# Self-attention heads on half the rows of TensorE each, and the cross-attention's context work merged into the output projection

### Which function is being tuned?

```python
B, N, D, NH, HD, S = 2, 1024, 256, 16, 16, 77

def self_attention(q, k, v):                     # [B, 16, 1024, 16] each
    attn = jnp.einsum('bhqd,bhkd->bhqk', q, k) * 16 ** -0.5
    attn = jax.nn.softmax(attn, axis=-1)
    out = jnp.einsum('bhqk,bhkd->bhqd', attn, v)
    return out.transpose(0, 2, 1, 3).reshape(B, N, D) @ proj_w + proj_b

def cross_attention_0(query, context, Wq, Wk, Wv, Wo):
    q = (query @ Wq.T)                           # 16 heads of 64
    k, v = context @ Wk.T, context @ Wv.T        # 4 heads of 64, repeated to 16
    attn = softmax(q k^T / 8)
    return (attn v) @ Wo.T

def cross_attention_1(query, context, w_concat): # 16 heads of 16, no projections of q, k, v
    ...

x = _layernorm(x + self_attention(...))
x = _layernorm(x + cross_attention_0(x, ctx, ...))
...
x = _layernorm(x + cross_attention_1(x, ctx, ctx, w_concat))
```

### Which lines change?

The two heads of a pair no longer stand side by side with 66 rows each: head 0 takes partitions 0 to 48 and head 1 partitions 64 to 112, with 48 rows for three products of parts (low times low is left out) and, in the column scores, one row for the maximum, which is rounded to one float32r. The order of the matmuls alternates between the two halves. The row scores of 1024 keys fill two banks and VectorE reduces them in one instruction; they are double buffered, and a pair's maxima are turned through the same buffers. The value matmuls and the turn of the output share one bank, the rows are two steps ahead, and the probabilities have six buffers in place of four. The weights of the context work are loaded in the heads' stage, and that work stands in the stage of the output projection, first its context products and then four heads ahead of each turn; ScalarE makes all its copies. In the second cross-attention ScalarE takes the next tile's exponentials before the last copy of this tile's probabilities, and no longer after it.

The diff is cut; of removed lines, those that the listing above shows are mostly left out.

```diff
-def self_attention_heads(nc, glob, scr):
+def self_attention_heads(nc, glob, w, scr):
     NQ = N // P
     NPR = B * NH // 2
     SB = 3
-    LEAD = 3
-    PB = 4
-    KR = 4 * HD + 2
-    NLD = 16 * 9
+    LEAD = 2
+    PB = 6
+    KS = 3 * HD
+    KR = KS + 1
+    NLD = 16 * 12
+    NU = 2 * NQ
     with ExitStack() as stack:
         c = Ctx(nc, stack)
-        qs = c.sb("at_qs", [KR, SB, 2, N], F32R)
-        ks = c.sb("at_ks", [KR, SB, 2, N], F32R)
-        zero = c.sb("at_zero", [2, 2, N], F32R)
+        qs = c.sb("at_qs", [P, SB, N], F32R)
+        ks = c.sb("at_ks", [P, SB, N], F32R)
+        ones = c.sb("at_ones", [1, N], F32R)
         prob = c.sb("at_prob", [P, PB, 4, 512])
...
-        mx = c.sb("at_mx", [P, SB, 2 * NQ, 2])
-        nm = c.sb("at_nm", [P, 2 * NQ])
-        nmp = c.sb("at_nmp", [2 * NQ, 2, P], F32R)
+        nm = c.sb("at_nm", [P, 2, NU])
...
-        s1 = c.ps("at_s1", [P, 3, 512])
+        s1 = c.ps("at_s1", [P, 2, 1024])
         s2 = c.ps("at_s2", [P, 3, 512])
...
+        to = pv[:].rearrange("p (c j d) -> p j c d", c=4, j=4)
...
         def ahead(i, kt):
...
+            return i + 1 + (kt + LEAD) // NQ, (kt + LEAD) % NQ
+        def order(kt):
+            return [(kt, 1, 0), (kt, 1, 1), (kt, 0, 0), (kt, 0, 1)]
...
                 def load(i):
                     q = i % SB
...
+                    for h in range(2):
+                        at, r0 = 64 * h, (2 * i + h) * HD
+                        part = [[scr["qk"][br, l, r0:r0 + HD, :] for l in range(2)] for br in range(2)]
+                        for k, l in enumerate((0, 1, 0)):
+                            sp.dma_start(qs[at + k * HD:at + (k + 1) * HD, q].bitcast(F32), part[0][l])                              .then_inc(ld[q], 16)
+                        for k, l in enumerate((0, 0, 1)):
+                            sp.dma_start(ks[at + k * HD:at + (k + 1) * HD, q].bitcast(F32), part[1][l])                              .then_inc(ld[q], 16)
                 def maxima(i):
                     q = i % SB
...
+                    sp.wait_ge(s1_done, turned_at(i) + 1)
+                    for h in range(2):
+                        sp.dma_start(qs[64 * h + KS:64 * h + KR, q].bitcast(F32)
+                                     .rearrange("a (q r) -> a q r", r=P), nmp[h * NQ:(h + 1) * NQ, i % 2].bitcast(F32))\
                           .then_inc(mrow[q], 16)
...
+                load(0)
+                sp.wait_ge(const_ready, 1)
+                for q in range(SB):
+                    for h in range(2):
+                        sp.dma_start(ks[64 * h + KS:64 * h + KR, q].bitcast(F32), ones[:].bitcast(F32))\
+                          .then_inc(one_rows, 16)
+                for i in range(1, SB):
                     load(i)
                 maxima(0)
...
+                for dst, name in zip(glob["e_weights"], ("ctxT", "WkT", "WvT", "WqR", "WoR")):
+                    sp.dma_start(dst[:], w[name].rearrange("(k p) n -> p k n", p=P)).then_inc(glob["e_w_loaded"], 16)
...
+                def score_rows(a, u, kh):
+                    q, n = a % SB, place(a, u)
+                    qt, at = u // 2, 64 * (u % 2)
+                    if u == 0 and kh == 0:
+                        pe.wait_ge(ld[q], NLD * (a // SB + 1))
+                    if kh == 0 and n >= 2:
+                        pe.wait_ge(s1_done, n - 1)
+                    mm = pe.matmul(s1[:, n % 2, kh * 512:kh * 512 + 512], qs[at:at + KS, q, qt * P:qt * P + P],
+                                   ks[at:at + KS, q, kh * 512:kh * 512 + 512], start=True, stop=True)
+                    if kh:
+                        mm.then_inc(s1_ready, 1)
...
+                def score_cols(i, m, kt, h, qh):
+                    q, n = i % SB, 32 * i + 4 * kt + m
+                    at = 64 * h
+                    if kt == 0 and m == 0:
                         pe.wait_ge(mrow[q], 32 * (i // SB + 1))
                     if n >= 3:
                         pe.wait_ge(p_ready, n - 2)
...
                 def values(i, kt):
                     pe.wait_ge(p_ready, 32 * i + 4 * kt + 4)
                     if kt == 0 and i:
...
+                        pe.wait_ge(to_done, i)
                     for j in range(4):
...
+                        mm = pe.matmul(pv[32 * j:32 * j + HD + 1, :], V[:, 2 * i + j // 2, kt], prob[:, (NQ * i + kt) % PB, j],
                                        start=kt == 0, stop=kt == NQ - 1)
                     mm.then_inc(pv_ready, 1)
...
+                def half_step(a, u, between=()):
+                    cols = list(between)
+                    for kh in range(2):
+                        if a < NPR:
+                            score_rows(a, u, kh)
+                        if cols:
+                            score_cols(*cols.pop(0))
+                    if u == 1 and 0 < a <= NPR:
+                        turn_maxima(a - 1)
+                pe.wait_ge(const_ready, 1)
+                for u in range(NU):
+                    half_step(0, u)
+                for u in range(2 * LEAD):
+                    half_step(1, u)
+                pe.wait_ge(one_rows, 16 * 2 * SB)
+                weigh_at = {7: 0, 8: 1, 10: 2, 11: 3, 13: 4, 14: 5, 16: 6, 17: 7}
                 for i in range(NPR):
                     for kt in range(NQ):
...
+                        a, ch = ahead(i, kt)
+                        cols = [(i, m, *x) for m, x in enumerate(order(kt))]
+                        for r in range(2):
+                            half_step(a, 2 * ch + r, cols[2 * r:2 * r + 2])
+                            at = 2 * kt + r
+                            if i and at + 2 * NQ in weigh_at:
+                                values(i - 1, weigh_at[at + 2 * NQ])
+                            if i and at == 4:
+                                turn_out(i - 1)
+                            if at in weigh_at:
+                                values(i, weigh_at[at])
...
+                        for m, (_, h, qh) in enumerate(order(kt)):
+                            n = 32 * i + 4 * kt + m
+                            if m == 0 and NQ * i + kt >= PB:
                                 act.wait_ge(pv_ready, NQ * i + kt - PB + 1)
                             act.wait_ge(s2_ready, n + 1)
...
+                            act.activation(prob[:, (NQ * i + kt) % PB, 2 * h + qh], s2[:, n % 3], ACT.Exp,
+                                           scale=float(HD) ** -0.5).then_inc(p_ready, 1)
+                            if kt == 1 and m == 1 and i:
+                                copy_out(i - 1)
...
+                dve.memset(ones[:].bitcast(F32), 1.0)
+                dve.memset(pv[:], 0.0).then_inc(const_ready, 1)
+                def row_max(a, u):
+                    n = place(a, u)
                     dve.wait_ge(s1_ready, n + 1)
...
+                    at = u % 2 * NQ + u // 2
+                    dve.tensor_reduce(nm[:, a % 2, at:at + 1], s1[:, n % 2], AX.X, ALU.max, negate=True)\
+                       .then_inc(s1_done, 1)
+                def round_max(a):
+                    n = turned_at(a)
+                    dve.wait_ge(s1_ready, n + 1)
+                    if a >= 2:
+                        dve.wait_ge(mrow[(a - 2) % SB], 32 * ((a - 2) // SB + 1))
+                    dve.tensor_copy(nmp[:, a % 2], s1[0:NU, n % 2, 0:P]).then_inc(s1_done, 1)
...
+                def rows(a, ch):
+                    if a < NPR:
+                        row_max(a, 2 * ch)
+                        row_max(a, 2 * ch + 1)
+                    if ch == 0 and 0 < a <= NPR:
+                        round_max(a - 1)
+                for ch in range(NQ):
+                    rows(0, ch)
+                for ch in range(LEAD):
+                    rows(1, ch)
                 for i in range(NPR):
                     for kt in range(NQ):
...
+                        rows(*ahead(i, kt))
+                        if kt == 2 and i:
                             normalise(i - 1)
...
-def attention_out(nc, glob, w):
+def attention_out(nc, glob, w, scr):
+    BS = B * S
+    LAST = FL - (FB - 1) * P
     with ExitStack() as stack:
         c = Ctx(nc, stack)
...
+        keys, vals = glob["e_keys"], glob["e_vals"]
+        xs = c.sb("c_xs", [P, 2, GT, D])
         xT = c.sb("c_xT", [P, KD, GW])
...
+                sp.wait_ge(o_done, STEPS)
+                sp.dma_start(scr["vals"].rearrange("b (h s) d -> s b h d", s=S), vstage[:]).then_inc(stored, 16)
+                sp.wait_ge(stored, 16)
+                for b in range(B):
+                    sp.dma_start(vals[:, b, 0:FB - 1], scr["vals"][b, 0:(FB - 1) * P]
+                                 .rearrange("(k p) d -> p k d", p=P)).then_inc(back, 16)
+                    sp.dma_start(vals[0:LAST, b, FB - 1], scr["vals"][b, (FB - 1) * P:FL]).then_inc(back, 16)
...
+                def context():
+                    pe.wait_ge(glob["e_w_loaded"], 80)
+                    for kv, wt in enumerate((wk, wv)):
+                        for mt in range(KD):
```

(178 more changed lines are left out.)

163 lines of the change are left out of this document (20 added, 143 removed).

### What did one profiled run look like?

One profiled execution on the slowest core, in us unless ns is written; L12 is line 12 of the kernel. 1 busy time (PEld: TensorE's weight loads), 2 busy tenths in 40 slices (PEclk: granted clock), 3 DMA queues, 4 the chain that ended last, 5 costly groups with the idle time before them and its releaser, 6 DMA issues. The chain is left out here.

```text
span 2154.3 us, 24967 instructions
## 1 busy us (share of the span) xinstructions
PE 1913.2 (89%) x8828; PEld 1344.2 (62%) x8828; DVE 1284.1 (60%) x2186; ACT 774.9 (36%) x1387; POOL 290.4 (13%) x286
## 2 busy tenths in 40 slices
PE   6999979999999755998899995799987877999997
PEld 5888955555555443666777774355555555878876
DVE  6535367888888243877543347577775784355353
ACT  4535405666666411222111210444532432222121
POOL 4001000000000100000640014243431000000000
PEclk9999967999999977999799998899997998999999
DMA  6213051333331013111842211200001400000000
GB/s 198 89 49 108 24 76 21 41 47 50 46 41 21 8 55 132 67 67 58 289 144 64 62 52 59 90 1 1 0 0 39 157 20 3 1 10 0 10 10 11
DMA packets 77441, 119.62 MB, mean 56 GB/s; under 512 B 12341, under 2 KB 58101, under 8 KB 77301
## 3 DMA queue, kind: packets, MB, share of 16 engines
q1 hardware_dynamic: 58645, 82.08, 15.4%
q0 software_dynamic: 13072, 31.00, 4.6%
q10 hardware_dynamic: 5616, 5.11, 0.7%
HBM read 90.22 MB, written 27.43 MB: 55 GB/s over the span
## 5 line engine op out<-in xcount | busy, mean ns | idle before, releaser
L531 DVE TENSOR_REDUCE at_mx<-at_s 128x1 f32<-128x512 f32 x512 | 319.4, 682 | 62.0 <-PE at_s L438 61.8
L516 ACT ACTIVATE at_prob<-at_s 128x512 f32<-128x512 f32 x512 | 266.4, 603 | 158.0 <-PE at_s L447 158.0
L2326 PE MATMUL i_hb<-i_h,mlp_w 128*128 128x512 f32 x1280 | 302.2, 398 | 2.5 <-DVE i_h L2425 2.3
L2326 PEld LDWEIGHTS i_hb<-i_h,mlp_w 128*128 128x128 f32 x1280 | 240.1, 190 | 63.7 <-DVE i_full L2447 6.1
L438 PE MATMUL at_s<-at_ks,at_qs 66*128 66x512 f32 x512 | 216.0, 437 | 12.6 <-DMA at_qs<-at_zero 12.6
L447 PE MATMUL at_s<-at_qs,at_ks 66*128 66x512 f32 x512 | 217.5, 432 | 3.1 <-ACT at_prob L516 3.1
L1988 PE MATMUL g_ch<-g_ws,g_hT 128*128 128x512 f32 (+1 forms) x448 | 182.6, 548 | 4.4 <-DVE g_qk L2107 3.2
L447 PEld LDWEIGHTS at_s<-at_qs,at_ks 66*128 66x128 f32 x512 | 98.7, 194 | 108.3 <-ACT at_prob L516 73.7
L184 PE MATMUL qkv_hb<-qkv_xs,qkv_w 128*128 128x512 f32 x576 | 134.8, 393 | 16.4 <-DVE qkv_w L257 13.4
L471 PE MATMUL at_pv<-at_prob,V 128*17 128x512 f32 x1024 | 137.8, 612 | 0.0
L184 PEld LDWEIGHTS qkv_hb<-qkv_xs,qkv_w 128*128 128x128 f32 x576 | 108.9, 190 | 40.1 <-issue 13.3
(11 more groups left out here) (299 smaller groups left out, 2887.4 us busy)
## 6 DMA issues: line engine op xcount, KB each, us to landing
e_share<-in_mlp_shares_dram SPq DMA_DIRECT2D x16, 704.0 KB, 4.1
scr_qk<-qkv_parts SPq DMA_DIRECT2D x16, 512.0 KB, 2.8
at_qs<-scr_qk SPq DMA_DIRECT2D x64, 128.0 KB
at_ks<-scr_qk SPq DMA_DIRECT2D x64, 128.0 KB
f_egu<-in_w_gu_dram SPq DMA_DIRECT2D x8, 704.0 KB, 10.4
qkv_w<-in_w_dram POOLq DMA_DIRECT2D x5, 1024.0 KB, 5.8
X<-in_w_dram SPq DMA_DIRECT2D x5, 1024.0 KB, 6.1
scr_slots_x<-f_zeros SPq DMA_DIRECT2D x39, 128.0 KB, 1.9
```

The source lines that it names most:

```text
L516: act.activation(prob[:, kt % PB, j], s2[:, n % 3], ACT.Exp, scale=float(HD) ** -0.5)\
L531: dve.reduce_max(mx[:, i % SB, u // 2, u % 2:u % 2 + 1], s1[:, n % 3], AX.X).then_inc(s1_done, 1)
L2326: mm = pe.matmul(out, read(lhsT(part)), read(rhs(part)), start=k == 0 and part == 0, stop=k == last and part == 1)
```

### What were the times without the change?

| what | value |
|---|---|
| time, median of 3 executions | 2168.63 us (2156.16 to 2169.33) |
| time of the profiled execution | 2156.22 us |
| its span | 2154.3 us |
| TensorE busy | 1913.2 us, 89% |
| VectorE busy | 1284.1 us, 60% |
| ScalarE busy | 774.9 us, 36% |
| stretch 500 to 600 us (heads) | TensorE 100.00, VectorE 85.31, ScalarE 69.32 us busy |
| stretch 300 to 340 us (first pair) | granted clock 0.50 |
| stretch 370 to 700 us (heads) | granted clock 1.00 |
| stretch 770 to 780 us | TensorE 0.00 us busy |
| stretch 810 to 820 us | TensorE 0.00 us busy |

### What did the forecast say?

TensorE sets the heads' pace; after the change VectorE was to become the limit. Heads 57, start 6 and context 38 sum to 101 us, from about 2166 to 2065 us, range 2035 to 2120.

### What happened to the run time?

The edit saved 2.7% of the run time.

| | before | after |
|---|---|---|
| time, median of 4 executions | 2162.39 us (2153.69 to 2169.33) | 2098.01 us (2089.17 to 2110.46) |
| ratio to before, 95% interval | | 0.9728 (0.969 to 0.9765) |
| profiled execution: span | 2154.3 us | 2087.6 us |
| heads: first and last turn of the maxima | 318.25 and 699.09 us | 315.57 and 680.28 us |
| heads: last turn of the output | 728.9 us | 719.2 us |

A forecast was written before the change was run, and what follows sets the result against it.

The forecast's parts named there:

- 57 + 6 us for the heads: Heads: 0.48 us less per step over 120 steps gives 57 us; the first pair and smaller start give 6 us.
- 38 for the context work: Context work: 19.5 us weight wait gone, about 12 us hidden behind the projection, another 7 us from overlap; 38 us.
- nothing for the second cross-attention: Second cross-attention: its change was counted as zero in the sum.
- a step of the heads: Heads: a step falls from 3.08 us to 2.6, which is 0.48 us less, 57 us over 120 steps.
- VectorE takes over as the limit: Heads: two reductions take 2.3 us a step, 2.45 with turns and normalising, while TensorE needs 2.1 us.
- the way to a slower kernel: Heads: TensorE stays at the 0.5 clock, a step takes about 4 us, 120 us more; time near 2230 us.
- Eight score matmuls, two at a time: Heads: scores of two heads side by side cost about 1.0 us a step, where they took 2.03 us.
- the start: Start of the heads: the first pair and a smaller start (short memset, fewer bytes) give 6 us.
- the wait for the weights: Context work: the weights arrive early, so the 19.5 us wait goes.
- the first turn of the cross-attention: Before this turn: of a 23.8 us wait, the values' way through HBM, about 12 us, hides behind the projection.
- the overlap of the context heads with the projection: Context heads beside a half-idle projection give 7 us, limited because ScalarE gets 32 more copies.

### Why was the prediction right in the total and wrong in the heads?

The forecast was 2065 us with a range of 2035 to 2120, faster by 101 us; the kernel came to 2098 us, 64 us faster. Direction and range held. The sum was 57 + 6 us for the heads, 38 for the context work, nothing for the second cross-attention; the trace has 10, 44 and 12.5. The main cause of the gain is the context work, its weights loaded early and its products moved under other work. That the time stayed inside the range is in part luck: a term counted as zero gave 12.5 us, while the heads, the largest term, missed by 53.

**What failed: the heads were to be 63 us shorter and were 10.** The prediction took a step of the heads (128 keys of two heads, eight steps a pair) from 3.08 us to 2.6: two heads share the array, TensorE needs only 2.1 us, and VectorE takes over as the limit. The sharing is real: matmuls of the two heads start at the same instant. Two things ate the gain, and a third gave some of it back.

1. The clock, the main cause. With the scores half as long, and with no value matmuls in five half-steps in a row of a pair's sixteen, TensorE has less matmul work and waits in between, and its granted clock fell from 1.0 to 0.5 in nine of fourteen pairs, for about 7 or 10 us each time. Pairs without a fall took 22.67 to 23.0 us, the others 24.5 to 26.5. Fourteen pairs took 340.7 us where 14 x 22.68 are 317.5: 23 us lost. Giving TensorE more to do, by issuing 20 score matmuls of a pair twice, kept the clock at 1.00 and all pairs at 23.1 to 23.9 us, though each had more work, and the kernel took 2087.65 us; with 12 doubled at other places of the pair the clock was 0.99 and the kernel, with the end of its heads still slow, took 2092.64; making a pair longer by one VectorE reduction let the clock drop to 0.84 on average, the pairs grow to 24.5 to 27.4 us and the kernel come to 2132.85 us. At the end of the heads, mostly the last pair, which has no rows beside it, such a fall cost 9 us: from the last turn of the maxima to the last turn of the output it took 38.9 us instead of 29.8, and 28.9 with the 20 doubled matmuls. That is 32 us in all. How much matmul work holds the clock, and where in a pair it has to lie, stays open. The prediction had named the clock only as the way to a slower kernel, at 0.5 for the whole stage; what came was a fall in most pairs. The Trainium skill, TensorE: Matmul & The Clock Gate, "A second HAM failure mode: psum-queue depth-cycling", describes such a swing between half and full clock when TensorE idles briefly between groups of matmuls; the granted clocks of 0.50 and 1.00 here agree.
2. The undisturbed pair, 22.68 us where 8 steps of 2.6 are 20.8: 26 us over fourteen pairs. Eight score matmuls, two at a time, take 1.32 us, not 1.0, and with the 0.98 us of values TensorE's own matmuls come to 2.30 us a step, 18.4 us a pair. The other 4.3 us are the turns and TensorE's waits in its fixed order for the maxima and the exponentials; their shares were not measured one by one. VectorE is not the limit that the prediction made it: with its reductions halved, 8 us a pair less, the undisturbed pair still took 21.95 us.
3. Against that, the first pair gave more than the 6 us forecast for the start. Up to its first turn 2.7 us, and from its turn to the next 24.0 us in place of 35.95: 14.7 us. Before, the clock had stayed at 0.50 through 300 to 355 us, where the changed kernel had 0.71. In every run with the new heads the second turn came 20.7 to 25.4 us after the first, and with the old heads put back 35.95; why the clock rises earlier was not tested. The shorter start itself gave 2.7 us of the 6.

**The context work** was forecast at 38 us and gave 44, by the mechanism named: the wait for the weights went from 19.5 to 1.1 us, that for the first turn of the cross-attention from 23.8 to 7.9. Those are 18.4 us, where 19.5 were forecast, and 15.9, where 12 were forecast; they leave 9.7 for the overlap of the context heads with the projection, where 7 were. The early loads and the moved products were not undone one by one. With the old heads in the changed kernel this stage still took 60.2 us, against 103.2 before, and the whole kernel 2106.41 us.

**The second cross-attention** was counted as zero without a row of it, and gave 12.5 us. The last copy of a tile's probabilities waits for turns that TensorE makes late, behind its projection in every second tile; the next exponentials stood behind it, and VectorE waited for those 23.3 us in all, now 10.3. With the order put back alone the stage took 132.3 us instead of 120.1.

So the measured 64 us are mainly the context's loads and products moved under work that was there anyway (44 of 66.7 us in the profiled executions); the remodelled heads gave 10.

### What carries over to other kernels?

Halving the matmul time of a stage that TensorE sets does not halve the stage: what is left may be too little to hold the clock, which then takes part of the gain back (32 us here). Look at the granted clock in stretches shorter than one period of the loop, and compare periods with and without a fall, before asking which buffer is too small. And a reordering of one line behind a wait (12.5 us here) can be worth more than a new tiling (10 us); count waits of every touched stage before calling one zero.

### What did the runs show of the hardware?

- Work that does nothing can pay: 20 redundant score matmuls a pair on the busiest engine moved the end of the heads from 719.2 to 702.2 us in the profiled executions. By the whole time the gain, about 7 us, isn't clear of noise.
- One reduction of 1.21 us more on VectorE in each of 16 pairs, 19.4 us, cost 32 us, and the clock fell further with it (0.89 to 0.84 in 355 to 675 us).
- 12 redundant matmuls a pair between the values held the clock nearly as well (0.99 in 355 to 675 us) as 20 in the stretch where it fell (1.00), but not at the end of the heads (0.50 in 690 to 719 us). Where in a pair the work has to lie stays open.
- The falls don't come in the same pairs from one execution to the next. With the same heads five pairs of fourteen were undisturbed in one profiled execution and two in another, whose heads ended 11 us later. The changed kernel's own times lie 21 us apart (2089.17 to 2110.46).
